# Causal attention in one core: the masked keys' values weighed by GpSimd and added with the identity, the softmax shift turned by VectorE through DRAM, and the loads in two halves

**Trace summary.** The page is one execution under the profiler, slowest core; times in us unless marked ns, Lnnn a source line. Parts: engine busy times, 40 slices in busy tenths (PEclk is TensorE's granted clock), DMA queues, the critical chain, the costliest instruction groups (busy, mean ns, idle before and its releaser), DMA issues.

```text
span 1132.6 us, 21906 instructions
## 1 busy us (share of the span) xinstructions
PE 1080.0 (95%) x8192; PEld 542.6 (48%) x8192; DVE 842.5 (74%) x1153; ACT 713.4 (63%) x1519; POOL 385.8 (34%) x945
## 2 busy tenths in 40 slices
PE   5999998999999999999989999999999989999998
PEld 3665554544444444444435444444444434444445
DVE  5567787678879787987867878878887878789213
ACT  2433333267776677777757776777777657767672
POOL 3211121354414341444224424442532433244301
PEclk9999999999999899999969999999999989999999
DMA  3585744392019000900280019002800460002033
GB/s 127 174 271 177 214 149 149 131 117 62 2 20 122 30 3 17 124 31 7 37 119 11 6 22 140 8 7 38 124 6 6 58 104 7 6 2 86 25 98 117
DMA packets 53390, 83.61 MB, mean 74 GB/s; under 512 B 6308, under 2 KB 36260, under 8 KB 49572
## 3 DMA queue, kind: packets, MB, share of 16 engines
q1 hardware_dynamic: 52132, 78.01, 32.9%
q0 software_dynamic: 1152, 4.19, 1.2%
HBM read 43.78 MB, written 33.55 MB: 68 GB/s over the span
## 4 chain that ended last, share of the span: by engine, by line
PE 75%; DVE 13%; ACT 4%; issue 4%; DMA 2%; POOL 0%; SPq 0%; ACTq 0%; DVEq 0%; POOLq 0%
PE ps_o L1189 22%; PE ps_s L1175 21%; DVE part_max L347 10%; PE ps_m L330 7%; PE ps_vr L733 4%; ACT probs L1039 4%; PE ps_qk L724 4%; PE ps_m L1220 3%; PE ps_o L1200 2%; PE ps_m L337 2%; PE ps_xt L782 2%; PE ps_qk L733 2%; PE ps_s L1164 2%; DMA x_in<-x 1%; PE ps_pieces L330 1%
## 5 line engine op out<-in xcount | busy, mean ns | idle before, releaser
L1039 ACT ACTIVATE probs<-ps_s 128x512 f32<-128x512 f32 (+3 forms) x1280 | 599.6, 536 | 249.6 <-PE ps_s L1175 241.5
L347 DVE TENSOR_REDUCE part_max<-ps_m 128x2 f32<-128x1024 f32 (+2 forms) x594 | 616.6, 1059 | 152.7 <-PE ps_m L330 115.1
L1175 PE MATMUL ps_s<-q_op,k_op 50*128 50x512 f32 (+3 forms) x1280 | 447.9, 429 | 10.0 <-ACT probs L1039 5.2
L330 PE MATMUL ps_m<-k_op,q_op 48*128 48x512 f32 (+3 forms) x1188 | 355.3, 419 | 16.6 <-DVE part_max L347 9.4
L1175 PEld LDWEIGHTS ps_s<-q_op,k_op 50*128 50x128 f32 x1280 | 210.7, 188 | 313.1 <-ACT probs L1039 214.2
L984 POOL TENSOR_SCALAR_AFFINE_SELECT probs<-probs 128x128 f32<-128x128 f32 x512 | 145.0, 292 | 485.7 <-ACT probs L1039 477.2
L1189 PE MATMUL ps_o<-probs,v_sb 128*32 128x512 f32 (+3 forms) x2560 | 307.9, 551 | 2.2 <-issue 2.2
L330 PEld LDWEIGHTS ps_m<-k_op,q_op 48*128 48x128 f32 x1188 | 169.3, 189 | 43.8 <-DVE part_max L347 33.8
L950 POOL TENSOR_TENSOR diag_weight<-ident,masked_weight 128x256 f32<-128x256 f32 x256 | 150.5, 623 | 40.7 <-ACT masked_weight L1005 40.7
L337 PE MATMUL ps_m<-mask,pick 64*128 64x64 bf16 (+1 forms) x932 | 96.5, 210 | 0.0
L1189 PEld LDWEIGHTS ps_o<-probs,v_sb 128*32 128x32 f32 x2560 | 51.1, 108 | 76.7 <-issue 38.1
(11 more groups left out here) (81 smaller groups left out, 715.9 us busy)
## 6 DMA issues: line engine op xcount, KB each, us to landing
parts_d<-parts SPq DMA_DIRECT2D x32, 512.0 KB, 4.7
q_op<-parts_d SPq DMA_DIRECT2D x42, 256.0 KB, 13.9
k_op<-parts_d SPq DMA_DIRECT2D x42, 256.0 KB, 16.2
vpad_d<-v_pad SPq DMA_DIRECT2D x32, 256.0 KB, 3.3
v_sb<-vpad_d SPq DMA_DIRECT2D x8, 1024.0 KB, 12.4
x_in<-x SPq DMA_DIRECT2D x8, 512.0 KB, 5.2
ffn_d<-ffn SPq DMA_DIRECT2D x8, 512.0 KB, 3.2
attn_t<-normed SPq DMA_DIRECT2D x128, 32.0 KB, 2.0
```

The lines of the kernel that those rows point to most:

```text
L330: last = pe.matmul(ps_m[:, f % ring * 2 + e, 0:width], self.q_op[rows, p, j, q0:q0 + P], self.k_op[rows, p, j, pc * CH:pc * CH + width], s ...
L347: dve.tensor_reduce(both, ps_m[:, bank:bank + 2, 0:width], AX_X, ALU.max).then_inc(self.piece_reduced, 1)
L1039: act.activation(probs[:, slot % PRING, 0:width], ps_s[:, bank_of("scores", slot, first, last), 0:width], ACT.Exp).then_inc(probs_ready, 1)
L1175: pe.matmul(ps_s[:, bank_of("scores", slot, first, last), 0:CH - q0], k_op[rows, p, h % 2, kt * P:(kt + 1) * P], q_op[rows, p, h % 2, u * ...
```

**Starting point.**

| what | before |
| --- | --- |
| median of 3 runs | 1134.02 us (1129.29 to 1135.19) |
| time of the profiled execution | 1134.35 us |
| its span | 1132.6 us |
| granted TensorE clock, mean | 0.983 |
| PE busy | 1080.0 us (95%) |
| PEld (weight loads) busy | 542.6 us (48%) |
| DVE busy | 842.5 us (74%) |
| ACT busy | 713.4 us (63%) |
| POOL busy | 385.8 us (34%) |
| chain that ended last | PE 75%, DVE 13%, ACT 4%, issue 4%, DMA 2% |
| DMA moved | 83.61 MB |

**Reference program.**

```python
att = jnp.einsum('bhqd,bhkd->bhqk', q, k) / np.sqrt(HEAD_DIM)   # B=2, H=16, T=2048, HEAD_DIM=16
att = jnp.where(causal, att, 0.0)      # masked scores are 0, not -inf
att = jax.nn.softmax(att, axis=-1)     # so every later key keeps the weight exp(0 - max)
out = jnp.einsum('bhqk,bhkd->bhqd', att, v)
...
x = x + attention(xn) @ w_out.T + ffn(xn)      # xn = layernorm(x), C = 256, all float32
```

**Change tried.**

- The masked keys: GpSimd multiplies `v_after` of the unit's four blocks with the keys' weights in one instruction of 128x512 elements (before, eight that made 16 diagonal matrices). TensorE adds the result by four matmuls of 128 columns with the identity as the moving operand, in place of sixteen with 32-column weights.
- The shift: VectorE transposes it in blocks of 32x32 as a fourth step behind the maxima. SyncE stores the result to DRAM with four DMAs, waits until they land, and loads `q_op`'s rows with four more. TensorE's four transposes of a unit, their place in the ring of score banks, and ScalarE's copy are gone, in both stages.
- The loads of the next group's q and k come in two halves of the tokens, the second behind the load of the values. TensorE waits for the second half only ahead of the pieces that read it.
- The ring's bank numbers run on from group to group.

```diff
--- before.py
+++ after.py
-TOKEN_SHIFT_AT = {(6, 0): 0, (6, 6): 1}
-
-
-SHIFT_AT = {(3, 3): 0, (3, 10): 1, (1, 2): 2, (2, 8): 3}
+
+
+WEIGHT_AT = {(3, 3): 0, (3, 10): 1, (1, 2): 2, (2, 8): 3}
 SV_AT = {(3, 2): 0, (3, 4): 1, (3, 7): 2, (3, 9): 3}
 FIRST_SV_AT = {(0, 0): 0, (0, 1): 1, (0, 2): 2, (0, 3): 3}
-MAX_STEPS = 3
+MAX_STEPS = 4
...
-            if (u, kt) in SHIFT_AT and not (u == NCH - 1 and last):
-                uses.append(("shift", SHIFT_AT[u, kt]))
             uses += [("scores", (KT0[u] + kt) * GH + at) for at in range(GH // 2, GH)]
     return uses
 
 
-def bank_of(what, which, first, last):
-
-    return (score_uses(first, last).index((what, which)) + 2 * first) % SRING
+def bank_of(what, which, G):
+
+    first, last = G == 0, G == B * NG - 1
+    before = sum(len(score_uses(g == 0, False)) for g in range(G))
+    return (before + score_uses(first, last).index((what, which))) % SRING
...
-        self.shift_t = sb("shift_t", [SHIFT_PARTS * GH, 2, CH])
+        self.shift_t = sb("shift_t", [P, 2, HW])
...
+        self.shift_d = nc.dram_tensor("shift_d", [2, SHIFT_PARTS, 2, GH // 2, CH], F32, kind="Internal").ap()
...
-    def load_scores(self, sp, i, p):
-
+    def load_scores(self, sp, i, p, half):
+
+        cols = slice(half * (T // 2), (half + 1) * (T // 2))
+        loaded = (self.front_loaded, self.back_loaded)[half][p]
         for r in range(len(Q_PARTS)):
             for e in range(2):
                 rows = slice(e * HALF + r * HD, e * HALF + (r + 1) * HD)
-                sp.dma_start(self.q_op[rows, p].bitcast(F32),
-                             self.parts_in[Q_PARTS[r], 0, i, p, e]).then_inc(self.q_loaded[p], 16)
-                sp.dma_start(self.k_op[rows, p].bitcast(F32),
-                             self.parts_in[K_PARTS[r], 1, i, p, e]).then_inc(self.k_loaded[p], 16)
+                sp.dma_start(self.q_op[rows, p, :, cols].bitcast(F32),
+                             self.parts_in[Q_PARTS[r], 0, i, p, e][:, :, cols]).then_inc(loaded, 16)
+                sp.dma_start(self.k_op[rows, p, :, cols].bitcast(F32),
+                             self.parts_in[K_PARTS[r], 1, i, p, e][:, :, cols]).then_inc(loaded, 16)
...
-        return (groups - (p == 0)) * self.LOADS
+        return (groups - (p == 0)) * 2 * self.LOADS
 
     def place_shift(self, sp, p, u, n):
 
         sp.wait_ge(self.shift_t_ready, n + 1)
+        sp.wait_ge(self.shift_loaded[u % 2], (n // 2 + 1) * self.SHIFTS)
+        by_block = self.shift_d[u % 2].rearrange("r e j (s b w) -> b s (r e j) w", s=SUB, w=HW)
+        for b in range(P // HW):
+            sp.dma_start(by_block[b], self.shift_t[b * HW:(b + 1) * HW, u % 2]).then_inc(self.shift_stored, 16)
+        sp.wait_ge(self.shift_stored, (n + 1) * (P // HW) * 16)
         for part in range(SHIFT_PARTS):
             for e in range(2):
-                row, at = e * HALF + ROWS + part, part * GH + e * 2
+                row = e * HALF + ROWS + part
                 sp.dma_start(self.q_op[row:row + 1, p, :, u * CH:(u + 1) * CH].bitcast(F32),
-                             self.shift_t[at:at + 2, u % 2]).then_inc(self.shift_loaded[u % 2], 16)
+                             self.shift_d[u % 2, part, e].unsqueeze(0)).then_inc(self.shift_loaded[u % 2], 16)
...
+        if k == 3:
+            dve.wait_ge(self.shift_ready, n + 1)
+            if n >= 2:
+                dve.wait_ge(self.shift_stored, (n - 1) * (P // HW) * 16)
+            dve.transpose(self.shift_t[:, u % 2], self.shift[:, u].rearrange("p s r h -> p (s r h)")).then_inc(self.shift_t_ready, 1)
...
-            def keep_shift(u):
-
-                act.wait_ge(ops.shift_turned, u + 1)
-                act.copy(ops.shift_t[:, u], ps_m[0:SHIFT_PARTS * GH, 0]).then_inc(ops.shift_t_ready, 1)
...
-            piece_behind_turn = {pieces_beside_tokens(*at).stop: u for at, u in TOKEN_SHIFT_AT.items()}
-
-            def turn_shift(u, pieces_before):
-
-                pe.wait_ge(ops.shift_ready, u + 1)
-                pe.wait_ge(ops.piece_reduced, pieces_before + MRING)
-                for s in range(SUB):
-                    last = pe.transpose(ps_m[0:SHIFT_PARTS * GH, 0, s * P:(s + 1) * P],
-                                        ops.shift[:, u, s].rearrange("p r h -> p (r h)"), ident[:])
-                last.then_inc(ops.shift_turned, 1)
...
-                        if f in piece_behind_turn:
-                            pe.wait_ge(ops.shift_t_ready, piece_behind_turn[f] + 1)
                         ops.score_piece(pe, ps_m, 1, f, 0, 0)
-                    if at in TOKEN_SHIFT_AT:
-                        turn_shift(TOKEN_SHIFT_AT[at], some.stop)
...
-        diag_weight = sb("diag_weight", [P, 2, GH * SUB, P])
+        v_masked = sb("v_masked", [P, 2, SUB, GH * HW])
...
-                    ops.load_scores(sp, i + p, 1 - p)
+                    ops.load_scores(sp, i + p, 1 - p, 0)
...
                     ops.load_values(sp, i + p, 1 - p)
+                    ops.load_scores(sp, i + p, 1 - p, 1)
...
-            def spread_weight(u, n):
-
+            def weigh_after(p, u, n):
 
                 pool.wait_ge(weight_ready, n + 1)
-                if not isinstance(n, int) or n > 0:
+                pool.wait_ge(v_after_ready, (n // NCH + 1) * 4)
+                if n > 0:
                     pool.wait_ge(masked_done, n)
-                for d in range(DIAGS):
-                    some = slice(d * GH * SUB // DIAGS, (d + 1) * GH * SUB // DIAGS)
-                    pool.tensor_tensor(diag_weight[:, u % 2, some], ident[:].unsqueeze(1).broadcast_to([P, GH * SUB // DIAGS, P]),
-                                       masked_weight[:, u, some].unsqueeze(2).broadcast_to([P, GH * SUB // DIAGS, P]),
-                                       ALU.mult).then_inc(diag_ready, 1)
+                by_head = v_after[:, p, u * SUB:(u + 1) * SUB].rearrange("p s (h w) -> p s h w", w=HW)
+                weight = masked_weight[:, u].rearrange("p (h s) -> p s h", s=SUB).unsqueeze(3).broadcast_to([P, SUB, GH, HW])
+                pool.tensor_tensor(v_masked[:, u % 2].rearrange("p s (h w) -> p s h w", w=HW), by_head, weight,
+                                   ALU.mult).then_inc(diag_ready, 1)
...
-                        spread_weight(0, unit_of(i, p, NCH))
+                        weigh_after(1 - p, 0, unit_of(i, p, NCH))
...
+                    if first and u == 0:
+                        weigh_after(p, 0, 0)
                     if u < NCH - 1:
-                        spread_weight(u + 1, unit_of(i, p, u + 1))
+                        weigh_after(p, u + 1, unit_of(i, p, u + 1))
...
-            def keep_shift(u, n, earlier, bank):
-
-
-                act.wait_ge(shift_turned, n + 1)
-                act.wait_ge(shift_loaded[u % 2], (earlier + 1) * SHIFTS)
-                act.copy(shift_t[:, u % 2], ps_s[0:SHIFT_PARTS * GH, bank]).then_inc(shift_t_ready, 1)
...
-            def turn_shift(u, n, bank):
-
-
-                pe.wait_ge(shift_ready, n + 1)
-                for s in range(SUB):
-                    last = pe.transpose(ps_s[0:SHIFT_PARTS * GH, bank, s * P:(s + 1) * P],
-                                        shift[:, u, s].rearrange("p r h -> p (r h)"), ident[:])
-                last.then_inc(shift_turned, 1)
...
-                pe.wait_ge(diag_ready, (G * NCH + u + 1) * DIAGS)
-                pe.wait_ge(v_after_ready, G * 4 + 4)
+                pe.wait_ge(diag_ready, G * NCH + u + 1)
                 for s in range(SUB):
-                    for h in range(GH):
-                        last = pe.matmul(ps_o[h * HW:(h + 1) * HW, s * P:(s + 1) * P],
-                                         v_after[:, p, u * SUB + s, h * HW:(h + 1) * HW],
-                                         diag_weight[:, u % 2, h * SUB + s], start=False, stop=False)
+                    last = pe.matmul(ps_o[:, s * P:(s + 1) * P], v_masked[:, u % 2, s], ident[:], start=False, stop=False)
...
-                if (u, kt) in SHIFT_AT and not (nxt and last):
-                    v = SHIFT_AT[u, kt]
-                    wait_for_bank("shift", v, i, p, first, last)
-                    turn_shift(v, unit_of(i, p, v + nxt), bank_of("shift", v, first, last))
...
-                                        pe.wait_ge(q_loaded[1 - p], ops.loaded(1 - p, i + 1 + p))
-                                        pe.wait_ge(k_loaded[1 - p], ops.loaded(1 - p, i + 1 + p))
+                                        pe.wait_ge(front_loaded[1 - p], ops.loaded(1 - p, i + 1 + p))
+                                    if ahead and f == PIECE0[NCH // 2]:
+                                        pe.wait_ge(back_loaded[1 - p], ops.loaded(1 - p, i + 1 + p))
```

More of the change, by code:

```diff
@@ L68 @@
 OUTS = B * NT
-DIAGS = 8
 OUT_CHUNKS = len(OUT_AT) // SUB
@@ L218, in __init__ @@
         self.shift = sb("shift", [P, NCH, SUB, SHIFT_PARTS, GH])
-        self.shift_t = sb("shift_t", [SHIFT_PARTS * GH, 2, CH])
+        self.shift_t = sb("shift_t", [P, 2, HW])
```

(56 more changed lines are left out.)

**Forecast.** Behind the first 220 us, TensorE and ScalarE were taken to hold each other up through a ring of three score banks. Terms -1 - 3 - 17 - 2 - 2 + 3 + 3 = -19 us gave 1115 us, 8 in 10 between 1102 and 1129 us.

**After the run.** The edit saved 2.9% of the run time.

The changed kernel took 1101.33 us (median of 4 runs) against 1133.93 us for the kernel before (4 runs): ratio 0.9709, 95% interval 0.9668 to 0.975, so 33 us less. One of the four runs of the changed kernel took 2932.06 us at a granted clock of 1.0, for a reason that no trace shows, and the ratio leaves it out (the other three: 1097.63 to 1101.72 us). The profiled execution has a span of 1098.7 us, 33.9 us less, at a mean granted clock of 0.997 (0.983 before).

The account below looks back on a forecast made before the run.

Parts of the forecast that it names:

- GpSimd and the DMA queues have slack: Behind the first 220 us, only TensorE's and ScalarE's work between score tiles or exponentials costs nearly its own time.
- forecast -15 us: Shift: 17 us gained on TensorE, 2 on ScalarE, 2 in the token stage, less 6 us of costs.
- 3 us against it for VectorE's transposes: VectorE gets 32 transposes of 128x32, about 0.1 us each: +3 us on an engine sometimes last.
- 3 us for SyncE's queue in the token stage: First shifts' round trip through DRAM, where SyncE's queue also feeds the stage: +3 us.
- forecast -4 us: Masked keys: about -1 us from four matmuls instead of sixteen, -3 us from TensorE's weight loads waiting for GpSimd.
- The 3 us counted for waits of the weight loads on GpSimd: Masked keys: fewer GpSimd multiplications save 3 us of the 8.0 us that TensorE's weight loads waited.
- The way to the other side: SyncE's shift transfers queue behind loads, 3 us late in 8 groups: 1158 us, or 1141 us; slower had chance 0.06.

**Why the forecast of 1115 us was wrong.**

19 us less was forecast and 33 us less came. The direction was right, but partly by luck: the two parts of the change from which the forecast took its gain, the shift and the masked keys, made the kernel slower without the third (1149.83 us against 1130.18 us), and for that third, the loads in halves, the forecast had no term. Below, "halves" stands for the loads of q and k in two halves, "shift" for the shift turned by VectorE and taken through DRAM, and "masks" for the masked keys weighed by GpSimd. By part, in the order halves, shift, masks; in another order the parts would get other shares:

- **The loads in halves: forecast nothing, measured -13 us.** The forecast held that "GpSimd and the DMA queues have slack" and had no term for the loads. This is the step that failed. With the halves alone the kernel took 1116.17 us beside 1130.18 us (ratio 0.9884). In the kernel before, the whole load of 3 MB kept the DMA engines full for some 25 us, the packets with TensorE's instructions came up to 26.2 us apart instead of 14, and three times TensorE stood for 1.3 to 3.0 us with no wait shown, after which its granted clock was 0.50 for 7 to 20 us. With the halves alone neither the halts nor the slow stretches behind them are left. That late instructions made the halts is argued from counts in the traces (each halt came where TensorE had issued some 500 matmuls and weight loads since the packet before), and not tested by itself. The marks stood in the profile before: three dips of the clock row, 3.0 us of TensorE's idle time in one piece released by "issue" (no wait shown), and ScalarE's longest wait of 3.5 us.
- **The shift off TensorE and ScalarE: forecast -15 us, measured -22 us** by the ratios (0.9884 with the halves alone, 0.9692 with halves and shift) and -18 us by the profiled spans (1113.9 and 1096.3 us). This is the main cause of the measured gain. The mechanism was right: four transposes and one copy a unit leave the ring of three PSUM banks through which TensorE hands the scores to ScalarE, and a group of four units takes 105.7 us instead of 108.0. Its terms can't be told apart: the forecast counted 3 us against it for VectorE's transposes, of which each takes 0.20 us, twice the estimate, and 3 us for SyncE's queue in the token stage, where the first group's load starts 2.7 us earlier and not later (226.20 instead of 228.87 us).
- **The masked keys: forecast -4 us, measured nothing.** Beside halves and shift they moved the ratio from 0.9692 to 0.9709, inside the intervals. TensorE's part was mis-sized: eight matmul records take 1.16 us, not the 1.04 us of eight transposes of that shape, and so are dearer than the sixteen matmuls' 1.08 us. The 3 us counted for waits of the weight loads on GpSimd didn't come either: their idle time ahead of the masked keys is 11.5 us after and was 11.6 us before. Put in alone the new form did give 11 us (0.9906), but by the same halts as the halves take away: TensorE has 1536 records fewer to fetch. The two together gave 0.9887, so the 11 us are not to be had twice.
- **The way to the other side was real, and the halves shut it.** The forecast named 1141 to 1158 us for the case that the shift's transfers queue behind the loads. With masks and shift but whole loads the kernel took 1149.83 us, TensorE waiting 26.2 us in seven times for the shift's rows, at a mean clock of 0.959. The forecast had 3 us in 8 groups and nothing for the clock; the waits were 3.7 us in 7 groups, and the slow clock behind them came on top. The shift alone took 1139.36 us. So the shift's 22 us are there only with the halves; the forecast gave a slower kernel a chance of 0.06, and didn't see that the loads in halves were what kept it off.

The parts, -13 - 22 + 2, make up the measured -33 us because each is the step from one ratio to the next.

**What to carry to other kernels.**

Judge a bulk load by what shares the DMA engines and its queue while it runs, instruction packets and small transfers on a deadline above all, and not by when its own data are needed: cut it and put the small ones between. Before taking a step off an engine by way of DRAM, look at what lies in the queue ahead of it at that moment of each group. When parts of a change may remove the same stall, measure them together as well as alone, since their gains needn't add; and look for the stall in the clock row and in idle time released by "issue".

**What the runs showed of the hardware that was not expected.**

- TensorE stood for up to 3.0 us in the middle of a DMA burst with no wait shown (4.6 us with the shift alone). In all seven halts of this kind it had issued 504 to 524 records since the start of the instruction packet before (16 KB, 252 to 256 records each), and it went on 3.2 to 3.8 us after the start of the late one.
- A halt of 3 us cost more by the clock than by itself: behind it TensorE ran 20 us at 0.50 (1.2 GHz), in 14 us of which it issued 70 matmul records where 101 was the pace at 1.00, and the group took 117.3 us instead of 107.7.
- Eight float32 matmul records of 128x128 by 128 columns took 1.16 us in each of 32 units, eight transposes of the same shape 1.04 or 1.09 us in seven of eight chunks of tokens (1.94 us in the first).
- A store of four small pieces behind a 3 MB load on the same queue took 13 us until the next step could be issued, against 3.75 us behind half of it.
